# Last relational layer of a graph network: 1,125 of 3,125 destinations by dense products instead of gathers

### What does this kernel compute?

```python
x = _layernorm(x + _L0_gnn_ref(...))   # three weighted GIN sums
x = _layernorm(x + _L1_gnn_ref(...))   # two relational layers, 65 edge types
x = _layernorm(x + _L2_gnn_ref(...))   # GCN sum
x = _layernorm(x + _L3_gnn_ref(...))   # 8 edge types:
    h0 = relu(x @ W_enc + b_enc)
    hW = einsum('nd,rdo->rno', h0, W_rel)
    msgs = hW[etypes, src]
    agg = segment_sum(msgs, dst)
    h1 = relu(agg + h0 @ W_self + bias)
    return h0 + h1
```

### What does the change do?

Pass 6 gathers only for the first 2000 destinations (16 blocks, 17 turns, 272 gathers). For the other 1125, counts of edges by (source, type, destination) are built during pass 4: VectorE makes one-hot tiles, TensorE multiplies them, ScalarE evicts the counts, and they are stored to HBM in 36 groups of 32 destinations x 8 types. In pass 6 they are loaded again; for each group TensorE multiplies the encoded features (in three bf16 parts, made in the GCN stage) with the counts in 50 products, 28 products in each quarter of a turn, and then the sums with the eight matrices of W_rel. The type of an edge travels with its source in the records that are sorted at the start. Waits are adjusted to the new order in which blocks end.

```diff
--- before.py
+++ after.py
@@ -69,6 +69,11 @@
 BATCH = 128
 LEARN = 4
 GIN, RGCN, GCN, REL = (0, 1, 2), (3, 4), 5, 6
+TYPED = 16
+NREL = TYPED + 1
+SUB = 32
+HEAD = 8
+SHARE = 28
 
 
 def bass_gnn(nc, A, out, scratch):
...
+    T0 = TYPED * BLK // 4
+    NT8 = TILES - T0
+    NU8 = -(-NT8 // UNIT_TILES)
+    NSUB = -(-(N - TYPED * BLK) // SUB)
+    STEPS8 = 2 * NB
+    assert T0 % UNIT_TILES == 0 and T0 * 4 == TYPED * BLK and SUB * R8 == DG
...
+    at_d = nc.dram_tensor("dense_t_d", (NSUB * 128, NB * DG), BF16, kind="Internal").ap()
+    fields_d = nc.dram_tensor("fields_d", (128, 3, NT8), BF16, kind="Internal").ap()
...
             away = under("away", [128, 3, 2 * SLOT])
+        with ExitStack() as early:
+            def under(name, shape, dt=F32):
+                return early.enter_context(nc.sbuf_tensor(name, shape, dt))
+
+            fields_8 = under("fields_8", [128, 3, NT8], BF16)
+            src_hot_8 = under("src_hot_8", [128, 2, 128, UNIT_TILES], BF16)
+            plain_8 = under("plain_8", [128, NQ, UNIT_TILES], BF16)
+            type_8 = under("type_8", [128, R8, UNIT_TILES], BF16)
+            cell_hot_8 = under("cell_hot_8", [128, 2, R8 * NQ, UNIT_TILES], BF16)
+            h0_hi_mid = under("h0_hi_mid", [BLK, NB, 2 * D], BF16)
+            h0_lo = under("h0_lo", [BLK, NB, D], BF16)
         w_hi = sb("w_hi", [128, TW], BF16)
...
+
+        def tiles_in(s, i):
+
+            return range(min(NT8, 12 * s + 3 * i), min(NT8, 12 * s + 3 * i + 3))
+
+        def steps_in(s, i):
+
+            return range(SHARE * (4 * s + i), SHARE * (4 * s + i + 1))
+
+        def subs_ended(s, i):
+
+            return [k for k in range(NSUB) if STEPS8 * (k + 1) - 1 in steps_in(s, i)]
+
+        def subs_weighed(s, i):
+
+            return [k for k in range(NSUB) if STEPS8 * (k + 1) + HEAD in steps_in(s, i)]
+
+        second = {}
+        for b in range(TYPED, NB):
+            need = -(-(min(BLK * (b + 1), N) - TYPED * BLK) // SUB)
+            second[max(2, -(-((STEPS8 * need + HEAD) // SHARE - 1) // 4))] = b
+        rel_order = [b for s in range(2, NREL) for b in (s - 2, second.get(s)) if b is not None] + [TYPED - 1]
+        assert sorted(rel_order) == list(range(NB)) and max(second) < NREL
+
+        def place(p, general, b):
+
+            return rel_order.index(b) if p == REL and not general else b
+
+        def sub_nodes(k):
+
+            return min(SUB, N - TYPED * BLK - SUB * k)
+
+        def typed_sums(first, n):
+            return table_blk[0:D, 2 * R8 * D + first:2 * R8 * D + first + n]
 
         def learn_steps(g):
...
 
-        def schedule(eng, general, turn, finish, setup=None):
-
-
-
+        def schedule(eng, general, turn, finish, setup=None, turns=None):
+
+            if turns and not general:
+                for s in range(turns):
+                    turn(s, s, None, s % 2, s // 2, s - 2 if s >= 2 else None)
...
                                 sp.wait_ge(sem("wide_stored", n), 64 * len(range(n, NB, 2)))
                         load_w65(1)
-                    if p == 4 and not general:
+                    if p == REL and not general:
+                        for s in range(NREL):
+                            for i in range(4):
+                                for k in subs_ended(s, i):
+                                    if k + 2 < NSUB:
+                                        sp.wait_ge(sem("agg_even"), 3 * NDG + k + 1)
+                                        sp.wait_ge(sem("agg_odd"), 3 * NDG + k + 1)
+                                        load_typed(k + 2)
+                                if i == 2 and s >= 2:
+                                    store_out(s - 2)
+                            if s in second:
+                                store_out(second[s])
+                        store_out(TYPED - 1)
                         continue
                     with sp.Fori(0, NB) as b:
                         if p in (2, 3):
...
                     sp.wait_ge(sem("stored"), before("stored", PASSES, general))
 
+            def load_typed(k):
+
+                sp.dma_start(cnt_in[k % 2][:, :], at_d[128 * k:128 * (k + 1), :])\
+                  .then_inc(sem("c_loaded", k % 2), 16)
+
+            def store_out(b):
+                sp.wait_ge(sem("rows_ready"), before("rows_ready", REL, False) + place(REL, False, b) + 1)
+                sp.dma_start(rows(out, b), z_blk[:, 0, :]).then_inc(sem("stored"), 16)
+
             passes((3,), False)
+            sp.wait_ge(sem("stored"), before("stored", 4, False))
+            sp.dma_start(fields_8[:, :, :], fields_d[:, :, :]).then_inc(sem("edges_in"), 16)
+            for k in range(NSUB):
+                sp.wait_ge(sem("evicted"), NU + min(8 * (k + 1), NT8))
+                sp.dma_start(at_d[128 * k:128 * (k + 1), :], cnt_in[k % 2][:, :])\
+                  .then_inc(sem("w_stored", k % 2), 16)
+            for n in range(2):
+                sp.wait_ge(sem("w_stored", n), 16 * (len(range(n, NDG, 2)) + len(range(n, NSUB, 2))))
             for n in range(NDG):
                 if n < 2:
                     sp.wait_ge(sem("wide_stored", 0), 64 * len(range(0, NB, 2)))
@@ -686,6 +788,9 @@
             store_t8(sp, NDG - 1)
             for n in range(2):
                 sp.wait_ge(sem("t8_stored", n), 32 * len(range(n, NB, 2)))
+            sp.wait_ge(sem("gcn_agg"), NDG)
+            load_typed(0)
+            load_typed(1)
             passes((REL,), False)
 
...
                     wide_chunk(b, c)
 
+            def evict_typed(x):
+
+                k = x // 8
+                if x % 8 == 0 and k >= 2:
+                    act.wait_ge(sem("w_stored", k % 2), 16 * (len(range(k % 2, NDG, 2)) + k // 2))
+                o = 4 * (x % 8)
+                place_of = cnt_in[k % 2][:, :].rearrange("p (a t d) -> p t a d", a=NB, t=R8)
+                for h in range(2):
+                    act.wait_ge(sem("built", h), NU + x + 1)
+                    last = act.activation(place_of[:, :, :, o + 2 * h:o + 2 * h + 2],
+                                          ring_8[x % 2][h][:, 0:R8 * NQ]
+                                          .rearrange("p (t a x) -> p t a x", t=R8, x=2), ACT.Copy)
+                last.then_inc(sem("evicted"), 1)
+
+            def keep_typed(k):
+
+                act.wait_ge(sem("agg_even"), 3 * NDG + k + 1)
+                act.wait_ge(sem("agg_odd"), 3 * NDG + k + 1)
+                if k >= 2:
+                    act.wait_ge(sem("rel_summed"), k - 1)
+                act.activation((both_s, hidden_s)[k % 2][:, :], tab_ps[k % 2][:, 0:DG], ACT.Copy)\
+                   .then_inc(sem("bottom"), 1)
+
...
                                 finish(i, b)
 
+                    def in_quarters(s, b):
+
+                        if b is not None:
+                            finish(0, b)
+                        for i in range(4):
+                            if p == 4:
+                                for x in tiles_in(s, i):
+                                    evict_typed(x)
+                            else:
+                                for k in subs_ended(s, i):
+                                    keep_typed(k)
+                            if b is not None:
+                                finish(i + 1, b)
+                            if p == REL and s in second and i >= 1:
+                                finish(i - 1, second[s])
+
                     def take_types(s):
 
...
             pe.wait_ge(sem("tab_dve"), 9 * NB // 2)
 
+            def build_typed(x):
+
+                w, t = x // UNIT_TILES, x % UNIT_TILES
+                if t == 0:
+                    pe.wait_ge(sem("cells"), NU + w + 1)
+                if x >= 2:
+                    pe.wait_ge(sem("evicted"), NU + x - 1)
+                if x == 0:
+                    pe.wait_ge(sem("tab_act"), before("tab_act", 4, False))
+                    pe.wait_ge(sem("tab_dve"), before("tab_dve", 4, False))
+                for h in range(2):
+                    half = slice(SLOT * h, SLOT * (h + 1))
+                    pe.matmul(ring_8[x % 2][h][:, 0:R8 * NQ], src_hot_8[half, w % 2, :, t],
+                              cell_hot_8[half, w % 2, :, t]).then_inc(sem("built", h), 1)
+
+            def typed_step(n):
+
+                k, a = n // STEPS8, n % STEPS8
+                if a == 0:
+                    pe.wait_ge(sem("c_loaded", k % 2), 16 * (len(range(k % 2, NDG, 2)) + k // 2 + 1))
+                    pe.wait_ge(sem("nm_kept"), 3 * NDG)
+                    if k >= 2:
+                        pe.wait_ge(sem("bottom"), 3 * NDG + k - 1)
+                    else:
+                        pe.wait_ge(sem("gcn_summed"), NDG)
+                moving = cnt_in[k % 2][0:BLK, :].rearrange("p (a n) -> p a n", a=NB)
+                if a < NB:
+                    pe.matmul(tab_ps[k % 2][:, 0:DG], h0_hi_mid[:, a, :], moving[:, a, :],
+                              start=(a == 0), stop=False)
+                    return
+                a -= NB
```

(141 more changed lines are left out.)

113 lines of the change are left out of this document (72 added, 41 removed).

### What did one profiled run look like?

How to read it: one execution, slowest core, us unless ns; L and a number is a source line. 1 busy time by engine, 2 the same in 40 slices (tenths; PEclk the granted TensorE clock), 3 DMA queues, 4 the chain that set the end, 5 groups by cost and what they waited for, 6 DMA issues and landing times.

```text
span 2589.6 us, 35751 instructions
## 1 busy us (share of the span) xinstructions
PE 1754.5 (68%) x12044; PEld 1102.8 (43%) x12044; DVE 1286.0 (50%) x3794; ACT 542.7 (21%) x1672; POOL 1204.6 (47%) x1287
## 2 busy tenths in 40 slices
PE   2889986898994667777674555655578655555554
PEld 1666653555653344444442333333345333333332
DVE  4776645933555456556543545554533234333431
ACT  2666751212432111122120000000012100000000
POOL 1000000000003777777746777777710277777775
PEclk6788887999997798889986766666679666666665
DMA  5465559795997244444433111111125211111111
GB/s 153 188 240 180 226 207 340 317 396 218 321 316 195 64 138 132 122 123 146 131 115 105 26 26 26 26 26 26 26 98 200 76 27 28 28 28 28 28 28 21
DMA packets 128393, 333.16 MB, mean 129 GB/s; under 512 B 75592, under 2 KB 82864, under 8 KB 108093
## 3 DMA queue, kind: packets, MB, share of 16 engines
q1 hardware_dynamic: 87665, 289.20, 32.1%
q0 software_dynamic: 40608, 42.35, 8.3%
HBM read 154.83 MB, written 176.62 MB: 128 GB/s over the span
## 4 chain that ended last, share of the span: by engine, by line
POOL 43%; PE 22%; issue 17%; DVE 8%; DMA 7%; ACT 2%; SPq 1%; POOLq 0%; ACTq 0%; DVEq 0%
POOL msgs L776 43%; PE sum_ps L1266 7%; PE tab_ps L1243 4%; DMA table_t65a<-table_two 2%; DMA dense_w<-dense_w_d 2%; PE tab_ps L1495 1%; PE tab_ps L1379 1%; PE sum_ps L1618 1%; PE tab_ps L1594 1%; PE sum_ps L1379 1%; PE tab_ps L1596 1%; DVE under_mark L1684 1%; DVE cell_hot L1771 1%; SPq L636 1%; PE sum_ps L1442 1%
## 5 line engine op out<-in xcount | busy, mean ns | idle before, releaser
L1442 PE MATMUL sum_ps<-hot,msgs 128*64 128x200 f32 x2496 | 732.9, 461 | 500.9 <-DMA msgs<-table_t,rows_now 206.4
L1442 PEld LDWEIGHTS sum_ps<-hot,msgs 128*64 128x64 f32 x2496 | 436.7, 187 | 742.9 <-DMA msgs<-table_t,rows_now 223.5
L776 POOL DMA_INDIRECT msgs<-table_t65a,rows_now x416 | 400.0, 962 | 670.0 <-DMA table_t65a<-table_blk 543.5
L776 POOL DMA_INDIRECT msgs<-table_t,rows_now x416 | 392.7, 944 | 286.1 <-DMA table_t<-table_blk 159.6
L776 POOL DMA_INDIRECT msgs<-table_t65b,rows_now x416 | 392.8, 944 | 159.0 <-issue 125.9
L2040 DVE TENSOR_SCALAR hot<-aux_ps,rel_now,w_now 128x200 f32<-128x200 f32 x832 | 340.1, 476 | 2.7
L1243 PE MATMUL tab_ps<-cell_hot,src_hot 64*128 64x50 bf16 (+1 forms) x3522 | 176.6, 241 | 56.4 <-DVE cell_hot L1771 48.3
L2054 DVE TENSOR_TENSOR acc<-acc,sum_ps 64x200 f32 (+1 forms) x78 | 27.5, 353 | 347.0 <-PE sum_ps L1442 342.4
L1243 PEld LDWEIGHTS tab_ps<-cell_hot,src_hot 64*128 64x128 bf16 x3522 | 155.2, 117 | 98.2 <-DVE cell_hot L1771 71.8
L1266 PE MATMUL sum_ps<-dense_w,x_nm 125*64 125x256 f32 (+1 forms) x1300 | 188.0, 409 | 0.4 <-DVE x_nm L1789 0.4
L2037 DVE TENSOR_SCALAR hot<-aux_ps,rel_now 128x200 f32<-128x200 f32 x416 | 145.0, 416 | 1.1 <-DVE rel_now L2025 0.2
(11 more groups left out here) (244 smaller groups left out, 2486.9 us busy)
## 6 DMA issues: line engine op xcount, KB each, us to landing
dense_w<-dense_w_d SPq DMA_DIRECT2D x24, 3200.0 KB, 13.1
dense_w_d<-dense_w SPq DMA_DIRECT2D x12, 3200.0 KB, 11.0
table_t65b<-table_blk SPq DMA_DIRECT2D x25, 924.0 KB
table_t65b<-table_blk SPq DMA_DIRECT2D x25, 896.0 KB
dense_c_d<-dense_c SPq DMA_DIRECT2D x12, 1600.0 KB, 14.5
cnt_in<-dense_c_d SPq DMA_DIRECT2D x12, 1600.0 KB, 7.4
table_t65a<-table_blk SPq DMA_DIRECT2D x13, 924.0 KB
table_t65a<-table_blk SPq DMA_DIRECT2D x13, 896.0 KB
```

Source lines behind the costliest of these rows:

```text
L776: pool.indirect_dma_start(out=msgs[:, u, j, :], out_offset=None, in_=table[:, :], in_offset=bass.IndirectOffsetOnAxis(ap=rows_now[:, u, j: ...
L1442: last = pe.matmul(sum_ps[u][0:D, 0:WIN], msgs[:, u, j, :], hot[:, u, j, :], start=(j == 0), stop=(j == TILE - 1))
```

### What were the times without the change?

| what | value |
|---|---|
| median of 3 runs | 2591.97 us (2586.64 to 2600.03) |
| profiled execution | 2591.47 us, span 2589.6 us, mean granted TensorE clock 0.782 |
| busy: PE, DVE, POOL, ACT | 1754.5 us (68%), 1286.0 us (50%), 1204.6 us (47%), 542.7 us (21%) |
| chain that ended last | POOL 43% (all gathers), PE 22%, issue 17%, DVE 8%, DMA 7% |
| gathers of pass 6 (L776, table_t) | 416, 392.7 us busy, 944 ns each |

### What was expected?

The last pass was taken as bound by gathers (about 520 us) before, by TensorE (some 430 us) after. Sum: 2592 - 90 (last pass) + 25 (counts) + 12 (decoding, splitting) = about 2540 us, range 2485 to 2600.

### Faster or slower?

Faster: a run takes 3.5% less time than it did.

The kernel takes 2504.68 us after the change (median, 2496.15 to 2506.24), against 2591.9 us before: a ratio of 0.9648, 95% interval 0.9625 to 0.967. The time is inside the predicted range, and 87 us are saved where 52 us were forecast.

What follows compares the result with a forecast made beforehand.

Steps and rivals of the forecast that it cites:

- The limit of the last pass: Last pass: TensorE becomes the limit at 26 us a turn against 20 for the gathers; 90 us saved.
- the products of features and counts: Last pass, TensorE: 112 bf16 products of 256 columns a turn, one every 0.11 us, 12.3 us a turn.
- The weighing by W_rel: Last pass, TensorE: multiplying the sums by W_rel was estimated at 3.5 us a turn.
- waits of 2 to 3 us: Last pass: TensorE's waits on ScalarE and VectorE, estimated at 2 to 3 us in each turn.
- The clock: Last pass: TensorE, nearly always busy, was expected to get its full clock, against 0.65 to 0.69 before.
- the strongest counter-case: Last pass: TensorE, broken up by waits, stays at lower clock, near 35 us a turn; some 2640 us; slower outcome given 0.12.
- The price in the second relational pass: Second relational pass: building counts (ScalarE 13 us, VectorE 6 more a turn) barely fits; about 1 us a turn, 25 us.
- The small terms: Start and GCN stage: type decoding and splitting h0 add about 12 us, by estimate.

### Why the direction was right and two sizes were wrong

**The main cause.** The last pass got shorter by nearly all of the 144 gathers that were removed, because the products that replace them run on TensorE underneath the 272 that are left. The pass with its tail (to the end of the kernel) fell from 540.8 to 375.0 us. With 47 of the 50 products of each group left out it was still 363.1 us, so they cost 12 us net; TensorE's clock was 0.72 in that run and 0.97 with them. Against these 166 us saved stand 74 us lost in the second relational pass. There VectorE's one-hots for the counts made the chain of VectorE (one-hots), TensorE (the products that build the counts) and ScalarE (their eviction) longer than a turn of 16 gathers: from 518.3 to 592.6 us, and back to 518.2 us with those one-hots left out.

**The limit of the last pass: the step that failed by size.** The prediction said that TensorE would become the limit there, with 26 us a turn against 20 for the gathers, and 90 us saved. The chain that ended last does run mostly over TensorE (60% of pass and tail, the gathers 7.6%), but the turn stayed at 343.5 / 17 = 20.2 us, level with the gathers. The mis-sized term is the products of features and counts, priced at 12.3 us a turn, all at 0.11 us. Half of them, those with the low part of the features, have only 64 columns and alternate between the halves of the PSUM tile; they start every 0.055 us, so 2.24 groups a turn take 2.24 x 25 x (0.109 + 0.055) = 9.2 us. The weighing by W_rel takes 2.24 x 1.12 = 2.5 us instead of 3.5, and the time in which TensorE is not busy is (344 - 313.6) / 17 = 1.8 us a turn, where waits of 2 to 3 us were set on top. With the low products made 128 columns wide, which is the price the prediction used, pass and tail grew by 39 us. That is half of the 76 us between the 90 us forecast and the 166 us measured. The weighing, 1 us a turn, and the waits, up to 1.2, come to 20 to 37 us over 17 turns by arithmetic; no run tested them alone. The Trainium skill, page TensorEngine Tiling (Array Packing), section When to Use Tiling, gives 2x column tiling for a left-hand side whose free dimension is 64. The trace agrees, with 0.055 against 0.109 us.

**The clock.** It was expected to be full in the last pass, with TensorE nearly always busy. It was 0.97 there, so nearly all of the stretch lay at the higher of the two levels, 2.4 GHz, with TensorE busy for 91% of it; before it was 0.65, with TensorE busy for 55%. With 47 of 50 products left out it was 0.72. This step held, and with it the strongest counter-case (35 us a turn at the lower clock, some 2640 us) fell away.

**The price in the second relational pass: the other step that failed by size.** The forecast was that the building of counts would barely fit and cost 1 us a turn, 25 us. It cost 74.3 us, 2.9 us a turn. The prices that it had were right (eviction 0.52 us against 0.55 estimated, VectorE's four products of a unit 1.8 us against 2). Two things were wrong. It took work that fits into 20 us on each engine as work that fits into the turn, and it gave no time to TensorE's products that build the counts, though TensorE's busy time in the pass rose from 300.9 to 417.8 us, 4.5 us a turn. In the pass TensorE waited 59.9 us for VectorE's one-hots, 50.6 us for the finished block's input that VectorE prepares and 48.7 us for evictions, with its clock at 0.65. With builds and evictions but no one-hots the pass was at 518.2 us, so these two engines alone fit, though TensorE's clock was higher in that run, 0.77 over the pass. With VectorE's widest product slowed by 0.83 us for each of 70 units, 58 us in all, the pass grew by 50 us, so VectorE's time lies almost fully on the chain.

**A cause that looked right and was not.** In the trace after, 71 gathers are lengthened by 52.8 us together, nearly all beside VectorE's widest one-hot product, which is most of the 74 us. The pass with the one-hots alone (no builds, no evictions) took 580.4 us through 62 us of such lengthening. Yet when that product was halved and had one operand in PSUM, so that it took the same 0.98 us, the lengthening fell to 12 us and the pass only to 586.7 us: GpSimd waited 60.6 us for the index rows of its next gathers instead of 24.0. The lengthened gathers are a second limit just below the first; taking most of the lengthening away gave 6 us at most.

**The small terms.** The start and the GCN stage were given 12 us for type decoding and for splitting h0; the stages outside the two passes changed by 6.7 - 1.4 + 0.8 = 6 us.

The errors ran against each other: the gain of the last pass was forecast 76 us too small and the price of the second pass 49 us too small, so that the total, 2504.68 us against 2540, looks better than its parts. What is not settled is how much of the 2.9 us a turn is VectorE's order of work and how much TensorE's clock in that pass: leaving out the one-hots raised the clock from 0.65 to 0.77 as well, and no kernel here raised it with the one-hots in place.

### What carries over to other kernels?

Sum the work per turn on each engine, but then walk once round the chain of waits between them: three engines that are busy for 47, 61 and 71% of the time can still need more than the turn. Before a product is priced, look at its columns and where they go, since two narrow ones may overlap. And when a trace shows an instruction lengthened by about the time that was lost, take the lengthening away alone before it is called the cause: here the wait simply moved.

### What did the runs show of the hardware?

A VectorE product with both operands in SBUF held up the gathers that GpSimd starts beside it: a gather of 0.94 us became up to 2.54 us long, 70 times beside the widest one-hot product of the counts (1600 elements, cell_hot). 54 of these gathers ended 0.81 to 0.83 us after that product; 16 ended 0.95 us after a further two-operand product that followed it. With one operand in PSUM, gathers that ran beside the product were not lengthened by it (0.94 to 0.98 us); the few longer ones, 20 of 416, overlapped other VectorE products with two operands in SBUF, and 14 of them ended 0.82 us after the one-hots of the sources (src_hot). The Trainium skill, page SBUF — State Buffer, section Who interferes with whom, says that a VectorE instruction with two SBUF inputs contends with a GpSimd instruction that reads SBUF. The trace agrees for the indirect gather (52.8 us in one pass). The same section tells of a probe in which tensor_tensor did not stall a DMA, and infers that it leaves descriptor generation alone. The gathers here were held up by tensor_tensor, so for the indirect form the measurement decides otherwise.

The PSUM operand had its price: the product of 1600 elements took 1.81 us instead of 0.98 us.
